# A graph layer's edge loop with 8 instead of 12 of 125 edge tiles built by column copies

### Which function is being tuned?

```python
h_nodes = mlp2(x, node_W1, node_b1, node_W2, node_b2)      # mlp2: silu(h @ W1 + b1) @ W2 + b2
h_edges = mlp2(edge_attr, edge_W1, edge_b1, edge_W2, edge_b2)
msg_in = concatenate([h_nodes[dst], h_nodes[src], h_edges], axis=-1)
msgs = mlp2(msg_in, msg_W1, msg_b1, msg_W2, msg_b2)
agg = segment_sum(msgs, dst) / maximum(counts, 1)[:, None]
out = x + mlp2(concatenate([x, agg], axis=-1), upd_W1, upd_b1, upd_W2, upd_b2)
out = x + layernorm(out) * ln_g + ln_b
return layernorm(out)
```

### Which lines change?

`SPECIAL` has 8 units of a round instead of 12, so 8 instead of 12 of a round's 125 tiles are built by copies, and 117 instead of 113 are gathered. The copies keep their split (53 columns a tile on VectorE, 75 on ScalarE); each engine loads its list once a unit instead of twice, and ScalarE computes the message of the unit before ahead of all its copies and not between two halves of them. On TensorE the sums of unit i - 2 move ahead of the second layer of unit i, and waits that another wait or the order on an engine implies are left out.

```diff
--- before.py
+++ after.py
@@ -32,13 +32,13 @@
 NB = 512
 EPS = 1e-5
 
-SPECIAL = [1, 3, 5, 7, 9, 11, 13, 15, 17, 19, 21, 23]
+SPECIAL = [2, 5, 8, 11, 14, 17, 20, 23]
 COLS = dict(vector=53, scalar=75)
 COLBUF = 4
 LEADIN = 4
 HALF_AT = 13
 LIST_AT = (21, 8)
-LOAD = dict(vector=32, scalar=40)
+LOAD = dict(vector=32, scalar=32)
 LISTED = 656
 WORDS = 4
 
@@ -811,7 +811,7 @@
         rr, j = place(r, i)
         c, at = chunk_of(j)
         if at == 0:
-            wait_alone(eng, e_in[c % 2], chunk_value(rr, c, 32))
+            eng.wait_ge(e_in[c % 2], chunk_value(rr, c, 32))
         eng.matmul(p_hid[:, i % 2, 0:HALF], w_e1[:, :], e_ring[:, spot(j), :], start=True, stop=True)\
            .then_inc(hid_mm, 1)
 
@@ -819,36 +819,36 @@
         base = r * ROUND
 
         def sums(i):
-            wait_alone(eng, hot_ok, base + i + 1)
-            if i >= SUMS:
-                wait_alone(eng, sum_ok, base + i - SUMS + 2)
+            if i >= ADD_LAG - 1:
+                wait_alone(eng, sum_ok, base + i - ADD_LAG + 3)
+            else:
+                wait_alone(eng, hot_ok, base + i + 1)
             eng.wait_ge(msg_ok, base + i + 1)
             window_sums(eng, i).then_inc(sum_mm, 1)
 
         hidden_mm(eng, r, 0)
         hidden_mm(eng, r, 1)
-        wait_alone(eng, hid_ok, base + 1)
+        eng.wait_ge(hid_ok, base + 1)
         hidden_mm(eng, r, 2)
         for i in range(n):
             rr, j = place(r, i)
             done = base + i + 1
-            wait_alone(eng, a_in[j % RING], a_value(rr, j))
-            wait_alone(eng, comb_ok, done)
             if i >= 2:
-                wait_alone(eng, msg_ok, done - 2)
-            eng.wait_ge(hid_ok, done)
+                sums(i - 2)
+            if i < ADD_LAG + 1:
+                wait_alone(eng, comb_ok, done)
+            if i < 2:
+                wait_alone(eng, hid_ok, done + 1)
+            eng.wait_ge(a_in[j % RING], a_value(rr, j))
             for k in range(TILES):
                 last = second_layer(eng, k, i)
             last.then_inc(second_mm, 1)
             if i + 3 < n:
-                eng.wait_ge(hid_ok, done + 1)
                 hidden_mm(eng, r, i + 3)
-            if i >= 2:
-                sums(i - 2)
-            wait_alone(eng, b_in[b_slot(j)], b_value(rr, j))
-            if j in SPECIAL:
+            if j in SPECIAL and i < ADD_LAG + 1:
                 for who in COLS:
                     wait_alone(eng, col_ok[who], cols_value(who, rr, j))
+            eng.wait_ge(b_in[b_slot(j)], b_value(rr, j))
             source_term(eng, i, j, b_slot(j)).then_inc(pre_mm, 1)
             step(i)
         for i in (n - 2, n - 1):
@@ -874,12 +874,10 @@
                 front(i + AHEAD)
             if j in (0, HALF_AT):
                 wait_alone(eng, list_in[j // HALF_AT], 32 * rr + 32)
-            starts_a = loaded_columns(eng, "scalar", j + LEADIN, 0, 2)
-            copied_columns(eng, "scalar", eng.copy, j + LEADIN, starts_a, 0, 2)
-            starts_a = loaded_columns(eng, "scalar", j + LEADIN, 1, 2)
             if i >= 1:
                 message(i - 1)
-            copied_columns(eng, "scalar", eng.copy, j + LEADIN, starts_a, 1, 2).then_inc(col_ok["scalar"], 1)
+            starts_a = loaded_columns(eng, "scalar", j + LEADIN)
+            copied_columns(eng, "scalar", eng.copy, j + LEADIN, starts_a).then_inc(col_ok["scalar"], 1)
             step(i)
         message(n - 1)
 
@@ -920,10 +918,8 @@
             hot_of(i)
             if j in (0, HALF_AT):
                 wait_alone(eng, list_in[j // HALF_AT], 32 * rr + 32)
-            starts_v = loaded_columns(eng, "vector", j + LEADIN, 0, 2)
-            copied_columns(eng, "vector", eng.tensor_copy, j + LEADIN, starts_v, 0, 2)
-            starts_v = loaded_columns(eng, "vector", j + LEADIN, 1, 2)
-            copied_columns(eng, "vector", eng.tensor_copy, j + LEADIN, starts_v, 1, 2).then_inc(col_ok["vector"], 1)
+            starts_v = loaded_columns(eng, "vector", j + LEADIN)
+            copied_columns(eng, "vector", eng.tensor_copy, j + LEADIN, starts_v).then_inc(col_ok["vector"], 1)
             if i >= ADD_LAG:
                 add_sums(i - ADD_LAG)
             step(i)
```

### Where does the old version spend its time?

How to read it: one execution, slowest core, us unless ns; L and a number is a source line. 1 busy time by engine, 2 the same in 40 slices (tenths; PEclk the granted TensorE clock), 3 DMA queues, 4 the chain that set the end, 5 groups by cost and what they waited for, 6 DMA issues and landing times.

```text
span 3642.1 us, 96208 instructions
## 1 busy us (share of the span) xinstructions
PE 2768.8 (76%) x16224; PEld 2164.9 (59%) x16224; DVE 2673.4 (73%) x19337; ACT 3127.3 (86%) x24583; POOL 2700.6 (74%) x2848
## 2 busy tenths in 40 slices
PE   4787877777777777777787777788777886877775
PEld 2665665656565556565565556566665665665664
DVE  4777777778777678677787777776776777777776
ACT  4998888888888888888888888888888888888885
POOL 4777777777777777777777777777777777777774
PEclk7877777777877777778778777777777777777776
DMA  7444444444444444444444444444444444444442
GB/s 221 91 100 101 88 96 88 91 100 95 94 99 91 85 101 91 98 100 89 97 91 86 100 95 94 100 85 90 101 92 98 100 89 100 85 90 100 95 94 45
DMA packets 257342, 350.27 MB, mean 96 GB/s; under 512 B 105688, under 2 KB 193069, under 8 KB 246862
## 3 DMA queue, kind: packets, MB, share of 16 engines
q1 hardware_dynamic: 163340, 245.92, 31.6%
q0 software_dynamic: 91424, 95.97, 14.5%
q10 hardware_dynamic: 1954, 2.14, 0.2%
HBM read 330.76 MB, written 13.01 MB: 94 GB/s over the span
## 4 chain that ended last, share of the span: by engine, by line
POOL 62%; issue 21%; PE 8%; DMA 5%; ACT 3%; DVE 1%; ACTq 0%; SPq 0%; POOLq 0%; DVEq 0%
POOL b_ring L800 62%; DMA b_ring<-b_table,src 5%; ACT colbuf L632 2%; PE p_pre L686 2%; PE p_pre L692 2%; PE p_hid L815 1%; PE p_sum L706 1%; PE p_pre L695 1%; ACT comb L717 1%; DMA work<-in_xT 0%; PE p_hid L378 0%; PE p_last L960 0%; DVE ends L513 0%; PE p_pre L390 0%; ACTq L617 0%
## 5 line engine op out<-in xcount | busy, mean ns | idle before, releaser
L800 POOL DMA_INDIRECT b_ring<-b_table,src x2825 | 2678.6, 948 | 865.8 <-issue 850.4
L632 ACT COPY colbuf<-shared 64x4 uint8 x22644 | 2270.4, 190 | 106.3 <-issue 94.3
L632 DVE COPY colbuf<-shared 64x4 uint8 x16001 | 1338.6, 192 | 268.0 <-issue 262.5
L692 PE MATMUL p_pre<-b_ring,ident 128*128 128x320 f32 (+1 forms) x1250 | 605.1, 575 | 701.2 <-DMA b_ring<-b_table,src 700.9
L686 PEld LDWEIGHTS p_pre<-wa_ring,comb 128*128 128x128 f32 x6250 | 978.2, 238 | 239.3 <-issue 202.8
L686 PE MATMUL p_pre<-wa_ring,comb 128*128 128x64 f32 x6250 | 1019.2, 323 | 78.5 <-ACT msg L711 76.0
L902 DVE SCALAR_TENSOR_TENSOR comb<-shared,p_const 64x640 f32<-64x640 int32 x625 | 554.0, 887 | 512.3 <-PE p_pre L686 481.4
L717 ACT ACTIVATE comb<-p_hid,b_e 64x320 f32<-64x320 f32 x1250 | 652.8, 522 | 213.9 <-PE p_hid L815 203.6
L706 PEld LDWEIGHTS p_sum<-hot_ring,msg 128*65 128x65 f32 x6250 | 589.7, 170 | 215.0 <-issue 132.8
L692 PEld LDWEIGHTS p_pre<-b_ring,ident 128*128 128x128 f32 x1250 | 255.7, 254 | 731.0 <-DMA b_ring<-b_table,src 730.1
L815 PE MATMUL p_hid<-e_ring,w_e 128*128 128x320 f32 x1250 | 600.2, 569 | 20.6 <-DMA e_ring<-in_edgeT 11.6
(11 more groups left out here) (106 smaller groups left out, 609.9 us busy)
## 6 DMA issues: line engine op xcount, KB each, us to landing
e_ring<-in_edgeT SPq DMA_DIRECT2D x250, 320.0 KB
shared<-in_dst_row SPq DMA_DIRECT2D x125, 640.0 KB
b_ring<-b_table,src POOLq DMA_INDIRECT x2825
e_ring<-in_edgeT SPq DMA_DIRECT2D x50, 400.0 KB
shared<-in_dst_row SPq DMA_DIRECT2D x25, 800.0 KB
wa_ring<-a_table SPq DMA_DIRECT2D x625, 16.0 KB
work<-in_xT SPq DMA_DIRECT2D x25, 250.0 KB
work<-in_x SPq DMA_DIRECT2D x25, 250.0 KB
```

The source lines that it names most:

```text
L632: end = copy(colbuf[:, special % COLBUF, at:at + 1].bitcast(U8), of[j])
L692: last = eng.matmul(p_pre[:, i % 2, 0:n * H], ident[:, :], b_ring[:, slot, 0:n, :].rearrange("p k n -> p (k n)"), start=False, stop=n == T ...
L800: eng.indirect_dma_start(b_ring[:, b_slot(i), k, :], None, b_table, bass.IndirectOffsetOnAxis(ap=src[:, u * TILES + k:u * TILES + k + 1], ...
```

### How fast was the old version?

| | before |
|---|---|
| time, median of 3 runs | 3640.44 us (3637.96 to 3642.55) |
| the profiled execution's own time | 3644.0 us |
| its span | 3642.1 us |
| mean granted TensorE clock | 0.771 |

### What was predicted before the run?

The prediction took GpSimd's back-to-back gathers of source rows to bound the kernel: 3640.4 us + 125.2 us for 100 more gathers - 1 us in the tail = 3764.6 us. It forecast 3765 us, range 3752 to 3774.

### Faster or slower?

Change in run time: +3.4%.

| | before | after |
|---|---|---|
| time, median of 8 runs each | 3640.12 us (3637.86 to 3644.61) | 3764.76 us (3762.65 to 3767.19) |
| ratio | | 1.034, 95% interval 1.0329 to 1.0351 |
| span of the profiled execution | 3642.1 us | 3762.5 us |
| mean granted TensorE clock | 0.771 | 0.727 |

A forecast was written before the change was run, and what follows sets the result against it.

The forecast's parts named there:

- The bound: From 64.8 to 3602.8 us GpSimd issues 2825 gathers of source rows back to back, and the other engines follow.
- The price: In the loop each added gather costs its period, 1.252 us, so 100 more gathers cost 125 us.
- What was said to be off the path: Removing a third of the column copies, about 757 us on ScalarE and 446 us on VectorE, doesn't move the end.
- The strongest way to be wrong: In the loop, other engines' work stretches gathers or gaps; period falls 42 ns to about 1.21 us; faster 0.02, same 0.02.
- The argument given against it: The gather period is 1.25 us from 75 to 150 us and from 1500 to 3500 us, at different ScalarE and VectorE loads.
- The tail: About 38 us after the last gather stay, with perhaps 1 or 2 us saved by less ScalarE and VectorE work.

### Why was the prediction right?

**The bound.** It said that GpSimd issues the gathers of source rows back to back and that everything else follows. That is the main cause of the outcome: 25 x 4 = 100 more gathers at 1.252 us each are 125 us, and the kernel went from 3640.12 to 3764.76 us, 124.6 us more. The chain between the first and the last gather grew from 3538.0 to 3660.3 us in the profiled executions, 122.3 us, and the median time by 2.3 us more; those are within the scatter of the two kernels' runs (7 and 5 us). Moving the special units from 12 to 8 in the kernel before, with nothing else of the change, gave 128.1 us in a second series, 3790.0 against 3661.9 us. The first gather started at 64.8 us before and at 62.8 us after, where the prediction had it stay; it lies between 62.1 and 65.6 us in all six traces, so this is scatter.

**The price.** It took the period of a gather, not its busy time. With the busy time alone (945 ns) the sum would have been 95 us, 30 us short. What a saturated engine costs for each item is the distance from start to start, and the 0.30 us that the profile calls "issue" belong to it: they stood unchanged when ScalarE's and VectorE's copies were nearly all left out. What the engine does in them no view shows.

**What was said to be off the path.** A third of the copies was taken to be worth nothing. ScalarE's copies fell by 771 us and VectorE's by 471 us (757 and 446 had been worked out), and none of it came back as time. With TensorE's new order, its missing waits and ScalarE's earlier message, but the 12 units of before, the kernel took 3657.3 against 3661.9 us, a ratio of 0.9973 to 1.0006. So the reordering, which was taken to be worth nothing, is worth at most some us, between 10 us gained and 2 us lost; TensorE's waits moved from one place to another. The single load of a list was in the full change but not in that run; that it is worth nothing rests on the 8 units alone giving the ratio of the whole change. The prediction doesn't speak of TensorE's granted clock, which fell from 0.771 to 0.727 with the change. It isn't the cause: with the reordering and 12 units it was 0.727 to 0.746, against 0.768 to 0.784 for the kernel before in that series, and the time did not rise, and with the 8 units alone it was 0.757 to 0.759 and the whole rise was there.

**The strongest way to be wrong.** It was that the gather or its gap is stretched by the work of the other engines, and shrinks by 42 ns with it. With 8 special units and one copy in place of each list's part (633 copies on each engine instead of 15096 and 10667) 2000 us of the loop held 1599 gathers, and 1598 with all copies; from the first gather to the last were 3659.2 us, and 3660.3 with all copies. The argument given against it, that the period is 1.25 us at two different loads of ScalarE, was of the right kind but weak, since ScalarE was 94% and 87% busy in the two; a run at 29% settles it. The Trainium skill (SBUF — State Buffer, SBUF: two separate sides) says that GpSimd can't write a transfer's descriptors while VectorE runs an operation in a two-port performance mode. Nothing of it is to be seen here: the gather's mean was 947 ns with 10667 column copies on VectorE and 947 ns with 633. In two other runs, where the gathers were longer, it was 956 ns with 10667 copies and 956 ns with 633. No run shows whether these copies use such a mode, so this neither confirms nor refutes the rule.

**The tail.** 1 us was taken off for a shorter tail, and this small term was wrong. There was no such gain: from the last gather's start to the end are 39.3 us before and 39.4 us after. The tail is the wait for the last rows (2.4 us) and then the last unit's sums and the last nodes' network and norms, and in the rows of its chain ScalarE has one instruction of 0.68 us.

### What carries over to other kernels?

When two engines share a kind of work, ask first whose start-to-start period sets the time; an 86% busy engine had slack, and one at 74% had none, because a quarter of its period isn't counted as busy. Work moved from the first to the second costs its full period there and gives nothing back, and the reordering around it didn't show here. To find how far the trade would pay in the other direction, leave the copies out and count: with nearly all copies left out, 16 instead of 8 special units in a round took the kernel from 3790.0 to 3537.6 us, about 126 us for each four, and what is left to find is whether ScalarE and VectorE can copy that much.

### What did the runs show of the hardware?

The same gather has more than one length, and the edits don't decide which. In the two traces of before and after the median was 945 and 944 ns. Four more kernels ran in a second series, on one chip, and there it was 956 ns in three of four traces:

```profile
L800 POOL DMA_INDIRECT b_ring<-b_table,src x2925 | 2797.0, 956 | 894.2 <-issue 879.1
```

That is the kernel before with the 8 special units alone, at a span of 3788.0 us. The kernel after with one copy in place of each part of a list, on the same chip and with the same 2925 gathers, had 2769.5 us of gathers, mean 947 ns, at 3765.0 us; its other four executions took 3788.45 to 3791.22 us, so one kernel has both levels of time, and its granted clock was 0.727 to 0.730 at either. 27.5 us more of gathers make up the 23.0 us between the spans (its first gather also starts 2.8 us earlier). In the run with TensorE's new order and the 12 special units of before the median was 956 ns from 1500 to 1600 us and 947 ns from 2400 us on, so it can change within an execution. With a bottleneck of 2925 serial items, 9 ns on each are 26 us or 0.7%, more than the 7 us over which the 8 runs of the kernel before spread in the first series. What switches it stays open, and whether the chip has a part in it too, since the record doesn't name the first series' chip.

The Trainium skill (Perfetto Trace Analysis, DMA Instruction — SWDGE (GPSIMD)) says that the profile ends such an instruction when its descriptors are written, not when the data have moved. The trace agrees: after the change the last gather's 0.94 us begin at 3723.13 us, and TensorE could use the rows 2.41 us after that start.
